# Sort by sources merged with the first tables, and first free slots of column groups by a triangle product

### What is the reference?

```python
h = jnp.maximum(_layernorm(x, axis=-1), 0.0)
# layer 0, for each edge and its type t of 4:
msg_in = jnp.concatenate([h[src], h[dst]], axis=1)
hid = relu(msg_in @ W1[t] + b1[t])
score = sigmoid(msg_in @ attn_w[t] + attn_b[t])
...
agg = zeros.at[dst].add(msgs)
# the next layer sums over the edges of each source:
m = segment_max(score, src); out = segment_sum(neighs * att, src)
```

### What does the change do?

Three things. The first free slots no longer go from group to group: a count product with a sliding row of ones (`slide`) leaves the sums of group k as a row of PSUM, and for 28 groups at once a product of these rows with a triangle matrix (`rows_before`, made by GpSimd) gives their first free slots in three copies, of which each keeps one 6-bit piece; `choose` takes the right rows in the slot product. By sources, the one-hot rows and the picks work on four columns in one instruction. And the sort by sources is written out beside the 50 windows of the first tables: 16 count groups with each of the first 13 windows, then 6 rank groups with each later one. In the tables the windows are no longer copied before the transpose, the bias is added by VectorE from rows broadcast by DMA instead of by a product of one row, and the weights are loaded after the first step of the layer norm.

```diff
     def hots(self, v, i):
...
+        if self.together:
+            c0, n = columns[0], len(columns)
+            v.tensor_tensor(self.hot_of(i, 0, n).rearrange("p (c b) -> p c b", b=self.n), bcast_mid(self.K["iota"][:, 0:self.n], n),
+                            bcast_last(self.bucket[:, c0:c0 + n], self.n), ALU.is_equal).then_inc(self.hot, 1)
...
+    def count(self, pe, k):
+        pe.wait_ge(self.hot, k + 1)
+        h, q, n = k // QH, k % QH, len(self.columns(k))
+        row = self.K["slide"][:, QH - 1 - q:2 * QH - 1 - q]
+        for j in range(n):
+            m = pe.matmul(self.count_bank[0:QH, h * self.n:(h + 1) * self.n], row, self.hot_of(k, j),
+                          start=(q == 0 and j == 0), stop=(q == QH - 1 and j == n - 1))
+        m.then_inc(self.used, 1)
...
-                m = pe.matmul(self.moves[k % 2], self.K["ones_b"][:, :], self.hot_of(KG + k, j), start=(j == 0), stop=(j == n - 1))
-            m.then_inc(self.summed, 1)
...
-            link(v.tensor_tensor(self.next[:, :], self.next[:, :], self.moves[(k - 1) % 2], ALU.add))
-            v.nop().then_inc(self.moved, 1)
-        link(v.tensor_tensor(self.part[:, :], self.next[:, :], self.K["masks"][:, 0:1].to_broadcast([P, self.n]), ALU.bitwise_and))
-        wait(v, self.ranked, k - 1)
-        v.tensor_copy(self.pieces[:, k % 2, :], self.part[:, :]).then_inc(self.based, 1)
...
+    def base(self, pe, b, first):
+        wait(pe, self.pieced, b - 1)
+        at = self.base_banks[b % 2][0:QR, 0:self.n]
+        for h in range(2):
+            pe.matmul(at, self.K["rows_before"][0:QH, 2 * b + h, :], self.counts[:, h, :], start=(h == 0), stop=False)
+        pe.matmul(at, self.K["ones"][0:1, 0:QR], first[0:1, :], start=False, stop=True).then_inc(self.based, 1)
+
+    def cut(self, v, link, b):
+        v.wait_ge(self.based, b + 1)
+        wait(v, self.pieced, b)
+        link(v.tensor_copy(self.whole, self.base_banks[b % 2][0:QR, 0:self.n]))
+        link(v.tensor_tensor(self.whole, self.whole, self.K["masks"][0:QR, 0:1].to_broadcast([QR, self.n]), ALU.bitwise_and))
+        v.tensor_copy(self.pieces[:, b, :], self.whole).then_inc(self.pieced, 1)
...
+    def pick(self, v, k, rows):
...
+            v.tensor_tensor(own, self.hot_of(KG + k, 0, n), self.psum[k % 2][0][:, 0:n * self.n], ALU.mult).then_inc(self.owned, 1)
+            v.wait_ge(self.owned, k + 1)
+            v.tensor_reduce(self.slot[:, c0:c0 + n], own.rearrange("p (c b) -> p c b", b=self.n), AX, ALU.add).then_inc(self.picked, 1)
...
-            sp.wait_ge(q["w_cleared"], 1)
+            sp.wait_ge(q["centred"], 1)
...
-            S_.count_hots(v)
...
-            S_.pick(v, link, rows_of(slot_s, row_s, q["rows_s"]))
+            for w in range(NW):
+                if w == COUNTING:
+                    S_.take_counts(v)
...
+                    for b in range(BLOCKS):
+                        S_.cut(v, link, b)
+                    S_.hots(v, KG)
+                    S_.hots(v, KG + 1)
+                for k in counted_with(w):
+                    S_.hots(v, k)
+                target_rows(w)
+                for k in ranked_with(w):
+                    if k + 2 < KG:
+                        S_.hots(v, KG + k + 2)
+                    S_.pick(v, k, rows)
...
-                    pe.matmul(pb[:, c, 0:half], hT[:, z, :], wb[:, 2 * c:2 * c + 2, :].rearrange("p a c -> p (a c)"), start=True, stop=False)
-                    m = pe.matmul(pb[:, c, 0:half], K["ones"][0:1, :], bias[0:1, 2 * c:2 * c + 2, :].rearrange("p a c -> p (a c)"), start=False, stop=True)
+                    m = pe.matmul(pb[:, c, 0:half], hT[:, z, :], wb[:, 2 * c:2 * c + 2, :].rearrange("p a c -> p (a c)"), start=True, stop=True)
...
-            for_windows(pe, products)
+            turn(0)
+            for w in range(NW):
+                if w + 1 < NW:
+                    turn(w + 1)
+                if w == COUNTING:
+                    S_.totals(pe)
+                    pe.wait_ge(S_.firsts, 1)
+                    for b in range(BLOCKS):
+                        S_.base(pe, b, off)
+                    pe.wait_ge(S_.pieced, BLOCKS)
+                products(w)
+                for k in counted_with(w):
+                    S_.count(pe, k)
+                for k in ranked_with(w):
+                    S_.slots(pe, k)
...
-            S_.count(pe)
-            S_.rank(pe)
```

More of the change, by code:

```diff
@@ L49 @@
 MANY = 4 * P
+QH, QB = KG // 2, 28
+QR = 3 * QB
+BLOCKS = KG // QB
+assert QH * 2 == KG and BLOCKS * QB == KG and QR <= P and QH <= P
 REG_DVE, REG_PE, REG_SP = 32, 64, 96
@@ L224, with __init__ @@
 class Ranking:
-    def __init__(self, s, K, name, n, ring, bucket, slot, psum, total, moves, place):
+    def __init__(self, s, K, name, n, ring, bucket, slot, psum, count_bank, total, base_banks, together, place):
         self.K, self.n, self.ring, self.bucket, self.slot, self.psum = K, n, ring, bucket, slot, psum
-        self.total, self.moves = total, moves
+        self.count_bank, self.total, self.base_banks, self.together = count_bank, total, base_banks, together
         self.per = 512 // n if n > 128 else COLS
[L235 to L238, removed]
+        self.counts = place(2 * n)[0:QH, :].rearrange("p (h n) -> p h n", h=2)
+        self.whole = place(n)[0:QR, :].bitcast(I32)
+        self.pieces = place(BLOCKS * n // 2)[0:QR, :].bitcast(BF16).rearrange("p (b n) -> p b n", b=BLOCKS)
+        self.own = place(2 * COLS * n).rearrange("p (z c) -> p z c", z=2) if together else None
+        self.hot, self.used, self.counted, self.totalled, self.firsts, self.based, self.pieced, self.ranked, self.owned, self.picked = (
+            s.sem(f"{name}_{x}") for x in ("hot", "used", "counted", "totalled", "firsts", "based", "pieced", "ranked", "owned", "picked"))
     def columns(self, k):
@@ L247, in hots @@
         wait(v, self.used, i - 3)
[L248 to L255, removed]
-        v.wait_ge(self.used, KG)
[L258 to L271, removed]
-                m = pe.matmul(self.moves[k % 2], self.K["ones_b"][:, :], self.hot_of(KG + k, j), start=(j == 0), stop=(j == n - 1))
-            m.then_inc(self.summed, 1)
[L275 to L299, removed]
@@ L301, in next_slots @@
-    def next_slots(self, v, link, k):
-        if k:
-            v.wait_ge(self.summed, k)
-            link(v.tensor_tensor(self.next[:, :], self.next[:, :], self.moves[(k - 1) % 2], ALU.add))
-            v.nop().then_inc(self.moved, 1)
-        link(v.tensor_tensor(self.part[:, :], self.next[:, :], self.K["masks"][:, 0:1].to_broadcast([P, self.n]), ALU.bitwise_and))
-        wait(v, self.ranked, k - 1)
-        v.tensor_copy(self.pieces[:, k % 2, :], self.part[:, :]).then_inc(self.based, 1)
@@ L311, in pick @@
[L311 to L321, removed]
+        wait(v, self.owned if self.together else self.picked, i - KG - 3)
+        columns = self.columns(i % KG)
@@ new lines, in hots @@
+        if self.together:
+            c0, n = columns[0], len(columns)
+            v.tensor_tensor(self.hot_of(i, 0, n).rearrange("p (c b) -> p c b", b=self.n), bcast_mid(self.K["iota"][:, 0:self.n], n),
+                            bcast_last(self.bucket[:, c0:c0 + n], self.n), ALU.is_equal).then_inc(self.hot, 1)
+        else:
+            for j, c in enumerate(columns):
+                o = v.tensor_scalar(self.hot_of(i, j), self.K["iota_b"][:, 0:self.n], self.bucket[:, c:c + 1], None, ALU.is_equal)
+            o.then_inc(self.hot, 1)
@@ new lines, in count, with take_counts @@
+    def count(self, pe, k):
[6 more added lines that the diff above has]
+        m.then_inc(self.used, 1)
+    def take_counts(self, v):
+        v.wait_ge(self.used, KG)
+        v.tensor_copy(self.counts, self.count_bank[0:QH, 0:2 * self.n].rearrange("p (h n) -> p h n", h=2)).then_inc(self.counted, 1)
@@ new lines, in totals @@
+    def totals(self, pe):
+        pe.wait_ge(self.counted, 1)
+        for h in range(2):
+            m = pe.matmul(self.total, self.K["ones"][0:QH, :], self.counts[:, h, :], start=(h == 0), stop=(h == 1))
+        m.then_inc(self.totalled, 1)
+    def base(self, pe, b, first):
+        wait(pe, self.pieced, b - 1)
+        at = self.base_banks[b % 2][0:QR, 0:self.n]
+        for h in range(2):
+            pe.matmul(at, self.K["rows_before"][0:QH, 2 * b + h, :], self.counts[:, h, :], start=(h == 0), stop=False)
+        pe.matmul(at, self.K["ones"][0:1, 0:QR], first[0:1, :], start=False, stop=True).then_inc(self.based, 1)
@@ new lines, in cut, with slots, columns_from @@
+    def cut(self, v, link, b):
[4 more added lines that the diff above has]
+        v.tensor_copy(self.pieces[:, b, :], self.whole).then_inc(self.pieced, 1)
+    def slots(self, pe, k):
+        pe.wait_ge(self.hot, KG + k + 1)
+        pe.wait_ge(self.pieced, k // QB + 1)
+        wait(pe, self.owned if self.together else self.picked, k - 1)
+        n = len(self.columns(k))
+        chosen = self.K["choose"][:, k % QB:k % QB + 1].to_broadcast([QR, P])
```

(180 more changed lines are left out.)

### What did one profiled run look like?

One profiled execution on the slowest core, in us unless ns is written; L12 is line 12 of the kernel. 1 busy time (PEld: TensorE's weight loads), 2 busy tenths in 40 slices (PEclk: granted clock), 3 DMA queues, 4 the chain that ended last, 5 costly groups with the idle time before them and its releaser, 6 DMA issues. The chain is left out here.

```text
span 9780.2 us, 143023 instructions
## 1 busy us (share of the span) xinstructions
PE 5577.8 (57%) x34719; PEld 4510.0 (46%) x34719; DVE 5440.3 (56%) x19560; ACT 2431.8 (25%) x7605; POOL 6447.8 (66%) x6770
## 2 busy tenths in 40 slices
PE   6665855778978101555668999844443444434443
PEld 3332433677854000544538999833333333333332
DVE  9995298456676401666647888843334333343333
ACT  0000100344411101676637888700000000000000
POOL 2777600777767777777716777567775777757775
PEclk9896655999967555788779999955555555555555
DMA  1000100222220100222239999822223222232223
GB/s 37 3 3 20 52 1 1 53 55 55 55 29 8 28 1 16 53 53 53 53 100 363 385 381 381 305 53 53 53 52 47 53 52 53 52 49 53 52 52 53
DMA packets 391319, 799.75 MB, mean 82 GB/s; under 512 B 164439, under 2 KB 200734, under 8 KB 390558
## 3 DMA queue, kind: packets, MB, share of 16 engines
q0 software_dynamic: 302976, 715.02, 25.4%
q1 hardware_dynamic: 87646, 79.63, 2.5%
q10 hardware_dynamic: 320, 0.80, 0.0%
HBM read 729.05 MB, written 65.95 MB: 81 GB/s over the span
## 5 line engine op out<-in xcount | busy, mean ns | idle before, releaser
L165 POOL DMA_INDIRECT edge_rows<-tab,all_slots x3328 | 3201.0, 962 | 1116.4 <-issue 974.0
L1757 PE MATMUL edge_psum<-edge_rows,edge_onehot 128*128 128x128 f32 x4992 | 1291.3, 440 | 1899.7 <-DMA edge_rows<-tab,all_slots 1681.0
L1757 PEld LDWEIGHTS edge_psum<-edge_rows,edge_onehot 128*128 128x128 f32 x4992 | 1111.8, 328 | 2078.9 <-issue 1851.1
L1746 DVE TENSOR_TENSOR acc_acc<-acc_acc,edge_psum 128x128 f32 x2496 | 716.9, 287 | 2032.6 <-PE edge_psum L1757 1761.3
L792 POOL DMA_INDIRECT all_x<-tab_src,all_slots x832 | 788.1, 947 | 771.5 <-POOLq L77 518.2
L1626 PE MATMUL edge_p_m<-edge_rows,edge_onehot 128*128 128x128 f32 x9984 | 1129.6, 276 | 46.3 <-ACT edge_rows L1558 42.4
L1626 PEld LDWEIGHTS edge_p_m<-edge_rows,edge_onehot 128*128 128x128 f32 x9984 | 1121.5, 192 | 54.4 <-issue 32.2
L466 POOL DMA_INDIRECT slots_d<-all_slots,pro_row_d x782 | 775.6, 992 | 413.1 <-issue 247.8
L1558 ACT ACTIVATE edge_rows<-edge_rows,edge_coef 128x128 f32<-128x128 f32 x3328 | 995.4, 387 | 174.3 <-DMA edge_rows<-tab,all_slots 174.0
L165 POOL DMA_INDIRECT edge_rows<-tab,edge_slots x832 | 812.2, 976 | 269.5 <-issue 253.2
L972 POOL DMA_INDIRECT slots_s<-acc_pays,acc_row_s x782 | 801.4, 1025 | 280.4 <-issue 251.8
(11 more groups left out here) (341 smaller groups left out, 10048.5 us busy)
## 6 DMA issues: line engine op xcount, KB each, us to landing
edge_rows<-tab,all_slots POOLq DMA_INDIRECT x3328, 2.6
tab<-tab_o SPq DMA_DIRECT2D x50, 512.0 KB, 2.6
all_x<-tab_src,all_slots POOLq DMA_INDIRECT x832
edge_rows<-tab,edge_slots POOLq DMA_INDIRECT x832, 2.5
tab_src<-all_x SPq DMA_DIRECT2D x50, 260.0 KB, 2.0
slots_d<-all_slots,pro_row_d POOLq DMA_INDIRECT x782, 2.1
slots_s<-acc_pays,acc_row_s POOLq DMA_INDIRECT x782, 2.1
tab<-acc_own SPq DMA_DIRECT2D x15, 640.0 KB, 3.6
```

Of the source, the lines that this page charges most:

```text
L165: pool.indirect_dma_start(out=rows[:, slot, j, :], out_offset=None, in_=table[:, :], in_offset=bass.IndirectOffsetOnAxis(ap=index, axis=0) ...
L1746: v.tensor_tensor(at, at, psum[:, slot % 2, j * P:(j + 1) * P], ALU.add).then_inc(q["added"], 1)
L1757: m = pe.matmul(psum[:, slot % 2, j * P:(j + 1) * P], onehot[:, slot % 2, j, :], rows[:, slot, j, :], start=True, stop=True)
```

### What were the times without the change?

| what | value |
| --- | --- |
| median of 3 runs | 9783.05 us (9778.31 to 9783.44) |
| the profiled execution's own time | 9782.45 us |
| its span in the trace | 9780.2 us |
| GpSimd busy | 6447.8 us (66%) |
| TensorE busy | 5577.8 us (57%) |
| VectorE busy | 5440.3 us (56%) |
| ScalarE busy | 2431.8 us (25%) |
| mean granted TensorE clock | 0.702 |

### What was predicted before the run?

The VectorE and TensorE chain was taken to bound the first 1,720 us, ending instead near 755 + 515 + 20 = 1,290 us, above the scatters' 1,225 us. 9,783 - 425 = 9,358 us; predicted 9,355 us, range 9,285 to 9,430.

### Did it help?

New time over old: 0.9498, so faster.

The changed kernel takes 9290.8 us (median of 8 runs, 9284.4 to 9295.2) beside 9783.2 us: a ratio of 0.9498, 95% interval 0.9488 to 0.9508, or 492 us less. The prediction was 9,355 us with a range of 9,285 to 9,430 us; the measured time lies inside it, 6 us above its lower end.

A forecast was written before the change was run, and what follows sets the result against it.

The forecast's parts named there:

- the place: Before the first edge stage: the VectorE and TensorE chain ends this part at 1,720 us while GpSimd's gathers idle 518.2 us.
- the direction: Whole kernel: faster by over 0.2% with chance 0.96, about 425 us less.
- the floor: GpSimd's 782 scatters by targets, about 1.3 us each, end near 1,200 us; about 1,225 us with loading the sorted slots.
- Everything later only moves forward: From the first edge stage on: work only starts earlier, so the kernel's time falls by the 425 us, to 9,358 us.
- that the chain stays above the floor: End of the prologue: VectorE and TensorE finish near 755 + 515 + 20 = 1,290 us, above the scatters' limit of about 1,225 us.
- Ranks by targets: First sort, 196 rounds: 3.3 us a round falls to near 2.6 us, TensorE the next limit; about 135 us earlier.
- Tables with the sort by sources: Merged loop: 13 windows at 8.5 us, 25 us first slots, 33 at 11 us, four short; about 515 us for 820.
- TensorE's order and its low clock: Merged tables and sort: TensorE in order, at 0.67 and 0.50 of its clock before, keeps about 515 us from being less.
- The bias products: First tables: these TensorE products go, counted at 96.6 us.
- The rival, slower by windows that hold up the sort: Merged loop: sort rounds wait for table windows, 50 windows take 20 us each; 9,830 us; slower by over 0.2%: 0.025.
- slower scatters: Prologue, part of the slower case: GpSimd's scatters slow down beside a busier VectorE; 9,830 us together, chance 0.025.

### Why was the prediction right, and where it was not?

**The main cause.** Before, the chain of VectorE and TensorE ended the prologue at 1,714 us, 513 us after GpSimd's last scatter. The change cut the chain by about 645 us, to 1,070 us, below the end of the scatters at 1,210 us. From there the scatters, which the change does not shorten, end the prologue: the first gather starts 14.7 us behind the last scatter, at 1224.4 us instead of 1718.9 us, and these 494.5 us are the whole gain (492 us by the median). With the last 128 of 782 scatters left out the kernel took 9165.5 us, and the chain ended the prologue again, its last work at 1075.5 us and the first gather at 1084.5 us.

**What cut the chain.** Four parts add up to the 645 us. With the tables' part alone put into the kernel before, it took 200 us less. Putting the old sort by targets back into the changed kernel lengthened the chain by 210 us. The merge was worth 50 us of chain: with the sort by sources behind the tables the chain ended at about 1,120 us. In that run the sort by sources took 332 us where it had taken 518 us, which is the last 186 us; with its four columns at once undone the merged chain grew by 112 us. The four come from different kernels, so that they add up shows only that they hardly depend on each other here. The change had some 147 us of slack to give away: of the 210 us that the old sort by targets cost the chain, only 63 us reached the first gather. So undoing the merge alone, or the four columns at once alone, cost nothing: the kernel took 9275.0 us and 9269.4 us. The merge, which gave the change its shape, bought nothing here that the rest had not already bought. Undoing both together was not run.

**Right: the place, the direction, the floor.** The prediction said that the chain ends the prologue, that the scatters keep their own pace of about 1.3 us, that they end near 1,200 us, and that with the load of the sorted slots they are a floor of about 1,225 us. The scatters ended at 1209.7 us and the first gather started at 1224.4 us. That the floor was met to 1 us is luck: the scatters ended some 10 us later than said, and what follows them took 15 us and not 25. "Everything later only moves forward" held to 0.3 us of the spans.

**Wrong: that the chain stays above the floor.** The prediction put its end at 1,290 us, as 755 us to the start of the tables, 515 us for tables and sort by sources merged, and 20 us behind them. It was 1,070 us: 677, 387 and about 5 us.

- Ranks by targets. The prediction let them gain 135 us, with TensorE as the limit at 2.6 us a round; they gained 205 us (their last row numbers moved from 809 to 604 us). They ran from some 165 us to 604 us for 196 rounds, about 2.2 us each, with VectorE busy for 195 of 200 us and TensorE for 142. So VectorE stayed the limit. The prediction does not say where its 2.6 us come from. In the kernel before, the three groups of matmuls that stay add up to 222 us in 91 rounds, 2.4 us each; but groups overlap, and all of TensorE's work, with the group sums still in it, kept it busy for only 191 of those 300 us, 2.1 us a round.
- Tables with the sort by sources. The prediction priced thirteen windows with counts at 8.5 us and 33 with ranks at 11 us: measured 85 us / 13 = 6.5 us and 279 us / 33 = 8.5 us. The prediction gave TensorE's order and its low clock (0.50 and 0.67 in the old stretches) as what keeps the sum high. For the ranks that was not it: with the sort behind the tables they ran at a clock of 0.50, as before, and still took 1.26 us a round for 2.07, because VectorE, their limit, had less to do. For the counts TensorE was the limit with 84 of 85 us, and merged it was granted 0.86; that this is why their term was too large is likely, but no run holds the clock apart from the rest.
- The bias products were counted at their own 96.6 us. Taken alone out of the kernel before they were worth 165 us: the granted clock of the tables rose from 0.66 to 0.98 without them, and the products that stayed took 389 and 416 ns instead of 559 and 574.

The predicted 425 us and the measured 492 us lie near each other only because the floor, which the prediction had 65 us below its chain, stopped the gain. The chain alone would have allowed more: with 128 scatters left out the first gather came 634 us earlier than in the kernel before. So the time fell in the range, near its lower end, by the term that was right and in spite of a chain that was 220 us off.

**The rival, slower by windows that hold up the sort,** did not come: the merged loop took 387 us where tables and sort took 820 us. Its second half, slower scatters, came in small: they ended 9 us later than before.

### What carries over to other kernels?

When the chain that ends a stage is to be cut, work out first when the work beside it ends: that is the most the cut can bring, and once the chain is below it, more overlap is only more code. Price the parts one by one against that floor; here the plain serial order with the cheap tables and sorts sufficed (9275.0 us). For several engines in one stretch, take an engine's busy time from the stretch and not as a sum of its groups, which overlap. And do not carry TensorE's clock from an old stretch into a new one: in the tables it went from 0.66 to 0.98 when one kind of product left.

### What did the runs show of the hardware?

- In the tables before, TensorE was busy for 276 of 300 us at a mean granted clock of 0.66, between its two levels of 1.2 and 2.4 GHz; 200 of its 700 matmuls had a contraction over one row. Without these it was busy for 109 of 130 us at 0.98. So the busier of the two stretches had the lower clock. The Trainium skill, TensorE: Matmul & The Clock Gate, "What's actually happening", says that the throttled clock is the default and that activity releases it. These two stretches show that being busy was not enough here; that the one-row products held the clock down is shown by taking them out, how is not. One-row products are not the only case: in the counts by sources behind the tables, products over all 128 rows with 50 columns, TensorE was busy for the whole of the 60 us from 790 to 850 us at a granted clock of 0.50.
- With the sort by sources behind the tables, TensorE ran at 0.50 in the sort and at 1.00 in the tables. Merged, it ran at 0.86 beside the counts and at 0.80 beside the ranks; merged with one-hot rows and picks column by column it ran at 0.67 over the whole loop. Only the merge and the form of the sort differ between these; no run says more of the cause.
- Scatters from GpSimd took 1,252 ns each beside the merged four-column one-hot rows of the counts and 961 ns beside single-column ones in the same loop. The Trainium skill, SBUF — State Buffer, "Who interferes with whom", says that a VectorE instruction with two inputs from SBUF contends with a GpSimd instruction that reads SBUF. The four-column form has two such tensors; the single-column one has one, and its bucket comes in as one number per partition. If a scatter counts as such a reading instruction, which no run shows, the slower scatters agree. But with the sort behind the tables the same instruction filled VectorE (all of the stretch from 790 to 850 us), and a scatter took 1,037 ns; no run settles why the merged loop was worse.
